# Reordering five engine programs of a two-layer block, with fewer transposes by DMA and more on TensorE

**Profiler page.** How to read it: one execution, slowest core, us unless ns; L and a number is a source line. 1 busy time by engine, 2 the same in 40 slices (tenths; PEclk the granted TensorE clock), 3 DMA queues, 4 the chain that set the end, 5 groups by cost and what they waited for, 6 DMA issues and landing times.

```text
span 377.0 us, 7835 instructions
## 1 busy us (share of the span) xinstructions
PE 361.0 (96%) x2538; PEld 340.6 (90%) x2538; DVE 302.5 (80%) x734; ACT 286.1 (76%) x766; POOL 253.8 (67%) x422
## 2 busy tenths in 40 slices
PE   7899899999999999999999999999999999999992
PEld 6799889999899989999899998999899997999992
DVE  4689768898878978799788988789787988758566
ACT  5987577868869688786868688786878866838763
POOL 5241347885588766887477865887578863378885
PEclk9999999999999999999999999999999999999998
DMA  8303998489965999579984999669994899468703
GB/s 268 109 3 162 234 247 245 118 259 284 271 208 174 258 294 289 157 234 239 300 286 105 275 288 273 192 210 239 302 287 119 271 254 256 172 186 231 195 30 111
DMA packets 61453, 81.39 MB, mean 216 GB/s; under 512 B 9445, under 2 KB 51173, under 8 KB 60517
## 3 DMA queue, kind: packets, MB, share of 16 engines
q1 hardware_dynamic: 56096, 65.95, 59.3%
q10 hardware_dynamic: 5316, 14.94, 16.2%
HBM read 41.16 MB, written 39.71 MB: 215 GB/s over the span
## 4 chain that ended last, share of the span: by engine, by line
PE 59%; DMA 17%; ACT 7%; POOL 5%; DVE 3%; POOLq 3%; issue 2%; ACTq 2%
PE bank L1093 37%; PE score L1093 19%; DMA x_turn<-x_kept 13%; DMA x_kept<-x_turn 3%; DVE xT_lo L1022 2%; POOL pT_lo L594 2%; ACTq L816 2%; POOLq L565 2%; POOLq L563 1%; ACT xn L666 1%; POOL yT_lo L599 1%; ACT xT_hi L807 1%; DMA p_turn<-in_L_attn_Wq_dram 1%; PE score L1195 1%; ACT xT_first L805 1%
## 5 line engine op out<-in xcount | busy, mean ns | idle before, releaser
L594 POOL TENSOR_TENSOR pT_lo<-p_turn,pT_hi 128x640 fp32r<-128x640 f32 (+7 forms) x60 | 87.8, 1473 | 21.5 <-ACT pT_hi L769 21.0
L1093 PE MATMUL bank<-v_hi,pT_lo 128*128 128x258 f32 x288 | 81.9, 285 | 2.0 <-POOL pT_lo L594 1.5
L1093 PE MATMUL bank<-v_lo,pT_hi 128*128 128x258 f32 x288 | 81.3, 282 | 0.0
L1093 PE MATMUL bank<-v_hi,pT_hi 128*128 128x258 f32 x288 | 81.0, 281 | 0.0
L548 POOL TENSOR_TENSOR o_rstd<-o_ss,minus_half 128x1 f32<-128x1 f32 x64 | 38.8, 611 | 48.7 <-ACT o_junk L824 48.6
L762 ACT ACTIVATE probs<-neg_scores,neg_max 128x128 f32<-128x128 f32 (+3 forms) x64 | 48.5, 770 | 17.8 <-DVE neg_max L989 12.1
L1093 PE MATMUL score<-xT_hi,g_lo 128*128 128x384 f32 (+4 forms) x176 | 61.8, 351 | 0.0
L1093 PE MATMUL score<-xT_hi,g_hi 128*128 128x384 f32 (+4 forms) x176 | 61.2, 348 | 0.0
L1093 PE MATMUL score<-xT_lo,g_hi 128*128 128x384 f32 (+4 forms) x176 | 61.1, 347 | 0.0
L989 DVE CUSTOM_DVE_ANT_0 neg_scores<-score,mask 128x128 f32<-128x128 f32 (+3 forms) x64 | 47.3, 746 | 14.7 <-PE score L1093 10.2
L1093 PEld LDWEIGHTS bank<-v_hi,pT_lo 128*128 128x128 f32 x288 | 54.4, 189 | 3.2 <-DVE y L1039 1.6
(11 more groups left out here) (120 smaller groups left out, 1014.0 us busy)
## 6 DMA issues: line engine op xcount, KB each, us to landing
x_sb<-in_L_attn_x_dram SPq DMA_DIRECT2D x32, 256.0 KB, 3.5
out_dram<-f_sb SPq DMA_DIRECT2D x31, 256.0 KB, 5.5
p_kept<-p_turn SPq DMA_DIRECT2D x8, 960.0 KB, 6.3
p_turn<-p_kept SPq DMA_DIRECT2D x32, 240.0 KB, 4.8
x_kept<-x_turn ACTq DMA_DIRECT2D x7, 1024.0 KB, 4.9
x_turn<-x_kept ACTq DMA_DIRECT2D x28, 256.0 KB, 6.0
p_kept<-p_turn SPq DMA_DIRECT2D x8, 704.0 KB, 3.1
p_turn<-p_kept SPq DMA_DIRECT2D x32, 176.0 KB, 5.6
```

The costliest lines, as they stand in the source:

```text
L594: nc.gpsimd.tensor_tensor(p_half(pT_lo, b, n), p_quads(n), p_half(pT_hi, b, n).bitcast(f32), ALU.subtract).then_inc(p_lo_ready, 1)
L1093: last = nc.tensor.matmul(dst, l, r, start=(i == 0), stop=(i == len(passes) - 1))
```

**Timings so far.**

| | before |
|---|---|
| median of three runs | 379.63 us (379.14 to 379.83) |
| profiled execution | 379.14 us, span 377.0 us |
| TensorE matmuls busy | 361.0 us (96%), 2538 instructions |
| VectorE busy | 302.5 us (80%) |
| ScalarE busy | 286.1 us (76%) |
| GpSimd busy | 253.8 us (67%) |
| DMA traffic | 81.39 MB, mean 216 GB/s |
| granted TensorE clock | 0.997 |

**Task.**

```python
q, k, v = x @ Wq, x @ Wk, x @ Wv
scores = jnp.einsum('bsd,btd->bst', q, k)
scores = jnp.where(causal_mask[None, :, :], m_inf, scores)
attn = jax.nn.softmax(scores * dim_k ** (-0.5), axis=-1)
out = jnp.einsum('bst,btv->bsv', attn, v) @ Wo
...
idx = jnp.argmax(jax.nn.log_softmax(logits) + gumbel)
out = jnp.einsum('btd,de->bte', x, W[idx]) + b[idx]
...
x = L0_attn_x
x = x + _layernorm(attention(_layernorm(x)))
x = x + _layernorm(ffn(_layernorm(x)))
```

**Patch.** The lists of all engines are reordered. In the first batch T0 to T3 go from TensorE to the DMA way. In the middle batches Y2 goes from the DMA way (N2, J2) to TensorE, X2 and X3 of the next batch move to the start of its list, D0 comes ahead of O0 in ScalarE's list, and F2' and F3' come ahead of O0 on TensorE. In the last batch T0 to T3, T6, T7 and Y0 go from the DMA way to TensorE, and F0 comes ahead of O6. The third group of warming matmuls has 17 in place of 23. A bound in a wait of step N, which served only N0 of the last batch, is dropped.

```diff
@@ -70,36 +70,36 @@
 
 
 
-    PE_FIRST = """I0 C0 I1 C1 C2 A0 X0' X1' I2 X2' G0' G1' X3' A1 S0 S1 G2' S2 G3' S3 I4 T0 T1 S4 S5 T2 T3 S6 V0 S7 V1 O0
-        O1 O2 V2 O3 V3 O4 G0 G1 O5"""
-    ACT_FIRST = """C0 I0 H0' H1' A0 X0' X1' H2' I1 X2' I2 H3' G0' G1' X3' C1 A1 I3 E0 G2' I4 G3' E1 H0 E2 H1 T0 H2 E3 T1 E4
-        E5 T2 H3 W0 V0 E6 T3 I5 V1 O0 D0 E7 O1 O2 O3 P4 V2 V3 X0 X1 P5 O4 X2 X3"""
-    DVE_FIRST = """L0' K0' I0 L1' K1' C1 C2 C3 L2' K2' I1 L3' X0' K3' X1' A0 I2 X2' G0' G1' X3' L0 M0 K0 L1 L2 I3 M1 A1 G2'
-        M2 K1 G3' L3 K2 I4 M3 B0 K3 B1 M4 M5 T0 Q4 Q5 T1 B2 B3 M6 T2 V0 Q6 M7 T3 V1 R0 Q7 R1 N0 I5 V2 R2
-        X0 X1 R3 V3 X2"""
-    POOL_FIRST = """L0' L1' L2' L3' L0 L1 L2 L3 C0 C1 C2 C3 P4 P5 C4"""
-    SP_FIRST = """A0' A1' A2' I0 A3' P2 Q2 P3 Y0 Q3 J0"""
-    PE_ORDER = """S0 S1 S2 S3 G2' G3' O6' O7' S4 F0' S5 V0 S6 Y3' F1' V1 S7 O0 F2' O1 F3' V2 V3 O2 O3 O4 G0 G1 O5"""
-    ACT_ORDER = """G0' G1' N0' O5' E0 N1' E1 P6' P7' G2' E2 E3 J0' G3' O6' N2' O7' H0 J1' N3' E4 J2' H1 F0' E5 P0 P1 H2 H3
-        V0 P2 W0 P3 Y3' F1' V1 E6 O0 D0 E7 O1 P4 V2 P5 V3 F2' X0 X1 O2 O3 X2 F3' O4 X3"""
-    DVE_ORDER = """G0' G1' X3' M0 M1 Q0 N1' R4' R5' N2' Q1 M2 M3 Q2 L0 Q3 G2' G3' K0 R6' L1 L2 K1 K2 R7' M4 B0 F0' Q4 M5 L3
-        K3 Q5 B1 B2 B3 M6 F1' Z0' V0 Y3' Z1' V1 M7 F2' R0 Q6 Q7 R1 F3' V2 N0 V3 X0 X1 Z2' R2 X2 R3 Z3'"""
-    POOL_ORDER = """N0' C5' P6' P7' J0' C6' L0 C7' L1 J1' J2' L2 L3 P0 U0' P1 N1' P2 N2' U1' N3' P3 C0 C1 P4 P5 U2' C2 C3
-        U3' C4"""
-    SP_ORDER = """A0' Y1' A1' Y2' A2' P0 J1' P1 J2' A3' Q0 Q1 P2 Q2 P3 Z0' Y0 Z1' Q3 Z2' J0 Z3'"""
-    PE_LAST = """G2' G3' S0 S1 S2 S3 S4 S5 S6 O6' S7 O7' F0' V0 V1 F1' O0 O1 F2' V2 V3 Y3' O2 O3 O4 O5 Y1 F3' O6 Y2 O7 F0
-        Y3 F1 Y4 F2 F3 F4"""
-    ACT_LAST = """G0' G1' O5' G2' P6' G3' E0 N0' E1 N1' E2 N2' E3 E4 P7' J0' J1' E5 O6' P0 P1 E6 O7' E7 J2' P2 P3 V0 F0'
-        V1 O0 P4 F1' O1 P5 N3' V2 V3 F2' O2 Y3' N0 O3 O4 P6 P7 O5 Y1 F3' N1 J0 O6 Y2 O7 N2 N3 Y3 F0 Y4
-        F1 N4 F2 F3 F4"""
-    DVE_LAST = """R4' X3' N1' G0' G1' R5' G2' M0 M1 G3' M2 N2' M3 Q0 Q1 Q2 M4 Q3 M5 M6 Q4 Q5 M7 R6' Q6 R7' Q7 F0' V0 V1
-        F1' Z0' R0 F2' R1 N0 V2 V3 Y3' Z1' Z2' R2 R3 R4 F3' R5 Y1 Y2 Z3' R6 R7 F0 Y3 F1 Y4 F2 Z0 Z1 F3
-        Z2 F4 Z3 Z4"""
-    POOL_LAST = """C5' N0' P6' P7' J0' J1' P0 P1 C6' N1' C7' N2' J2' P2 P3 U0' C0 U1' C1 P4 P5 U2' N3' C2 C3 C4 P6 C5 P7
-        U3' J0 C6 N0 C7 N1 N2 N3 U0 U1 N4 U2 U3 U4"""
-    SP_LAST = """Y1' J1' P0 Y2' P1 Q0 P2 J2' Q1 Q2 P3 Q3 Y0 Z0' Z1' Z2' J0 Z3' Z0 Z1 Z2 Z3 Z4"""
-
-    WARM = (22, 11, 23)
+    PE_FIRST = """I0 C0 I1 C1 A0 X0' X1' C2 I2 G0' G1' X2' S0 S1 A1 X3' S2 S3 G2' G3' I4 V0 S4 S5 V1 S6 O0 S7 O1 V2 O2 V3
+        O3 G0 G1 O4 O5"""
+    ACT_FIRST = """C0 I0 H0' H1' A0 X0' X1' I1 H2' I2 G0' G1' X2' H3' I3 C1 X3' E0 E1 A1 H0 E2 I4 G2' G3' E3 H1 H2 H3 V0 W0
+        I5 P0 E4 E5 V1 P1 O0 D0 P2 E6 O1 E7 V2 O2 P3 V3 X0 X1 O3 P4 P5"""
+    DVE_FIRST = """L0' K0' I0 L1' K1' C1 I1 L2' K2' L3' A0 X0' X1' C2 I2 K3' C3 G0' G1' X2' L0 M0 L1 M1 K0 L2 L3 K1 X3' M2
+        Q0 I3 A1 K2 Q1 Q2 B0 M3 G2' K3 G3' I4 Q3 B1 B2 B3 M4 M5 Q4 Q5 V0 V1 M6 M7 R0 Q6 Q7 R1 V2 N0 X0
+        X1 V3 R2 R3 G0 I5 G1"""
+    POOL_FIRST = """L0' L1' L2' L3' L0 L1 L2 L3 P0 P1 P2 C0 C1 C2 P3 C3 P4 P5"""
+    SP_FIRST = """I0 A0' A1' A2' A3' P0 Q0 P1 Q1 P2 Q2 P3 Y0 Q3 J0 A0"""
+    PE_ORDER = """S0 S1 S2 S3 G2' G3' O6' O7' S4 Y2' S5 F0' S6 V0 V1 F1' Y3' S7 F2' F3' O0 O1 V2 V3 O2 O3 O4 G0 G1 O5"""
+    ACT_ORDER = """G0' X2' G1' O4' N0' N1' X3' O5' E0 P6' E1 P7' E2 G2' G3' E3 J0' N2' O6' O7' H0 J1' Y2' E4 N3' H1 E5 H2
+        P0 H3 V0 W0 V1 P1 F0' E6 P2 P3 Y3' F1' D0 E7 O0 O1 P4 V2 P5 V3 X0 X1 O2 O3 F2' F3'"""
+    DVE_ORDER = """M0 R4' M1 X2' X3' M2 N1' R5' Q0 Q1 M3 G2' Q2 L0 Q3 G3' K0 L1 L2 K1 R6' K2 R7' M4 B0 Y2' Q4 M5 L3 K3 Q5
+        B1 B2 B3 F0' M6 V0 F1' V1 Q6 Y3' M7 F2' Z0' F3' Q7 R0 V2 R1 N0 V3 X0 X1 Z1' R2 R3 Z2' G0 Z3' G1"""
+    POOL_ORDER = """C4' N0' C5' P6' P7' J0' L0 C6' C7' L1 J1' L2 L3 N1' N2' P0 U0' P1 P2 P3 N3' U1' C0 C1 P4 P5 C2 C3 U2'
+        U3'"""
+    SP_ORDER = """Y1' A1' A2' P0 J1' P1 A3' Q0 Q1 P2 Q2 P3 Z0' Y0 Q3 J0 Z1' Z2' A0 Z3'"""
+    PE_LAST = """S0 S1 S2 T0 G2' S3 G3' O6' T1 T2 Y2' S4 O7' F0' S5 V0 T3 S6 F1' O0 S7 O1 V1 Y3' V2 F2' F3' O2 O3 Y0 V3
+        O4 T6 O5 F0 T7 O6 Y1 Y2 O7 F1 Y3 F2 Y4 F3 F4"""
+    ACT_LAST = """G0' X2' G1' O4' X3' O5' E0 P6' P7' G2' T0 E1 E2 G3' O6' E3 J0' T1 N0' Y2' E4 T2 N1' N2' O7' F0' J1' N3'
+        E5 T3 V0 O0 F1' O1 V1 Y3' N0 V2 E6 P4 F2' P5 O2 F3' Y0 O3 E7 V3 O4 T6 O5 T7 F0 O6 Y1 N1 N2 N3 Y2
+        O7 Y3 F1 Y4 N4 F2 F3 F4"""
+    DVE_LAST = """X2' M0 R4' X3' R5' M1 M2 T0 G2' M3 N1' G3' R6' T1 M4 Y2' T2 Q4 F0' R7' M5 Q5 V0 T3 F1' M6 Z0' M7 R0 R1
+        V1 Y3' F2' V2 F3' Z1' R2 Y0 R3 V3 Z2' R4 Z3' T6 R5 F0 T7 Z0 R6 Y1 Y2 F1 R7 Y3 F2 Y4 Z1 F3 F4 Z2
+        Z3 Z4"""
+    POOL_LAST = """C4' C5' P6' P7' C6' J0' N0' N1' C7' J1' U0' N2' C0 U1' C1 N3' P4 C2 P5 C3 U2' U3' C4 C5 N0 U0 C6 N1 N2
+        N3 C7 U1 N4 U2 U3 U4"""
+    SP_LAST = """Y1' J1' P2 Q2 Z0' Z1' Z2' Z3' Z0 Z1 Z2 Z3 Z4"""
+
+    WARM = (22, 11, 17)
 
     AHEAD = {"W": 1, "R": 1, "A": 2}
 
@@ -1043,7 +1043,7 @@
                         for t in range(t0, t1):
                             added = Job(b, "O", t)
                             dve.wait_ge(bank_drained[added.bank], added.used + 1)
-                        dve.wait_ge(x_turned, min(b.count(NP, n + 1), NP * (B - 1)))
+                        dve.wait_ge(x_turned, b.count(NP, n + 1))
                         turned = y_slot(n).rearrange("p (q k t s) -> p t k q s", q=QUADS, k=KC, t=2)
                         for t in range(t0, t1):
                             last = nc.vector.transpose(turned[:, t % 2], y[:, t, :].rearrange("p (k q a) -> p k q a", k=KC, q=QUADS))
```

**Estimate beforehand.** TensorE was taken to bound the kernel nearly everywhere. Added work of 4.9 us, less 4 (middle stalls), 1.5 (first batch) and 1 (tail), gave minus 1.6 us: 378.0 us forecast, range 374.5 to 381.5.

**After the run.** New time over old: 1.0053, so slower.

The changed kernel takes 381.88 us (median of 4 runs, 381.63 to 382.50) against 379.73 us for the kernel before in the same comparison. The ratio is 1.0053, 95% interval 1.0027 to 1.0079: 0.5% slower. The profiled execution after took 380.77 us with a span of 379.0 us, where before it was 379.14 and 377.0 us, so the spans differ by 2.0 us.

What follows compares the result with a forecast made beforehand.

Steps and rivals of the forecast that it cites:

- The price of the added work: On TensorE: 47 more transposes at 0.11 us each, 5.2 us, less some 0.3 us for six fewer warming matmuls: plus 4.9 us.
- The gain in the middle batches: TensorE's once-per-batch waits for xT_lo mostly vanish, with D0 ahead of O0 and F2', F3' filling TensorE: minus 4 us.
- The first batch: In the first batch, TensorE's waits for pT_lo and xn, 2.5 us together, can shrink as S0 starts earlier: minus 1.5 us.
- The tail: After TensorE's part of the chain, 8.7 us to the end: F0 finished earlier leaves less behind O7, minus 1 us.
- The way named for the other side: x_turn load stays late, stalls remain, only added transposes count: about 382 us; chance of slower by over 0.2%: 0.27.

**Why the prediction was wrong.**

The kernel got 2.15 us slower (379.73 to 381.88 us), where 378.0 us and a faster kernel were forecast. The main cause of the slower time is work added to an engine that has no slack: the last batch's new lists put 33 more transposes on TensorE, and these lists alone make the kernel before take 381.85 instead of 379.79 us. That work was in the forecast. What turned its sum from -1.6 to +2.0 us was the first batch, whose new lists were to give 1.5 us and cost about 1.6 us instead: with the old ones put back the changed kernel takes 380.25 us. The middle batches give the same amount back. On one chip, with the old first and the new last lists, the kernel takes 381.85 us with the old middle lists and 380.25 us with the new ones.

In the two traces the terms of the sum come out like this: added work +4.9 us by the price of a transpose, middle batches -4.9, first batch +2.7, tail -0.7, together 2.0 us.

- **The price of the added work was right.** 47 more transposes at 0.11 us less six warming matmuls, 4.9 us, were forecast. 33 transposes that nobody reads, added to the last batch of the kernel before, lengthened its last stretch from 64.48 to 68.10 us, 0.11 us each. A transpose's own record is 0.27 us long; the difference is overlap with its neighbours. The Trainium skill, page "TensorE: Matmul & The Clock Gate", Part 4 (PE-mode transpose), gives about 275 ns for a 128x128 transpose of bf16 within a kernel. The length of the record here, of a float32 transpose, agrees (273 ns); the 0.11 us by which a packed stream grows is what had to be counted.
- **The gain in the middle batches was about right in size, wrong in its reason.** Minus 4 us was forecast, because the load of the next x, issued behind the first output tile's squares on ScalarE, now comes ahead of them. In the traces the middle stretch went from 257.41 to 255.13 us although 24 transposes (2.6 us) came in, so 4.9 us of lost pace came back and no wait is left; by the times above it is 1.6 + 2.6 = 4.2 us. But that one move alone, made in the kernel before, gave 380.14 against 379.28 us: the load can't leave before its store has landed (5.0 us behind the store's issue, 4.96 us before), and the wait moved from xT_lo (3.9 us) to y (3.7 us). Nor did moving Y2 to TensorE alone help (383.27 us). What the traces show is an earlier store. In the middle batches of the kernel before it is issued 22.9 us behind the batch's first score tile, in the changed kernel 22.1 us, with the way from there to the landing as long as before (12.9 to 13.8 us). Y2 gives TensorE 0.44 us more to do in the meantime. The two together are 1.2 us, more than the lost pace of each batch (some 0.7 us). With the load's move alone the store stayed at 22.9 us, with Y2 alone it came at 23.4 us. In ScalarE's new list two roundings of probabilities (P1, P2) and a step of the linear layer (F0') stand behind the store and no longer ahead of it; whether these moves bring the 0.7 us wasn't tried. That the earlier load does no harm here may be because F2' and F3' now stand ahead of the first output tile, so that ScalarE may wait for the store without making y late; that pair of moves by itself wasn't tried either.
- **The first batch was the failed step of the sum.** The prediction took 1.5 us off: the waits for pT_lo and xn were to shrink as S0 starts earlier, and no new wait was put in. S0 does start earlier, 18.04 in place of 18.65 us, and the old waits up to batch 1 shrank by 1.9 us. But waits of 4.5 us that were new or longer came in, so that TensorE waits 8.0 us in place of 5.4 us. 1.4 us of work left this batch, and S0 of the next batch still starts 1.34 us later: 2.7 us of new idle time, an error of 4.2 us in this term. Some 1.8 us of it is early, net of the waits that went: the first weight product waits 0.9 us, the first product of x 0.6 us, and with the second weight product A1 moved behind S1, S0 waits 1.1 us for g_lo, the low part of the projected keys. Some 0.9 us is the next x: its store is issued 3.05 us earlier, at 31.91 us, yet the load lands only about 0.5 us earlier, at 47.1 us, a trip of 15.2 us in place of 12.7 us, and TensorE waits 2.1 us for xT_lo. In the old order the product O4, of the probabilities and values of tile 4, stands ahead of that wait. Here it stands behind, and couldn't have filled it: its probabilities landed at 49.9 us. This is not one odd trace. In the six traces with the old first lists the trip is 12.7 to 13.7 us and the wait at most 0.9 us, in three with the new ones 14.8 to 16.1 us and 1.6 to 2.1 us. The probabilities of tiles 0 to 3 now share the DMA engines with the trip (from 28 to 50 us these moved 5.45 MB in 2750 packets, before 4.80 MB in 1727); with those four back on TensorE the load landed at 45.6 us, but another wait of 4.0 us opened and the kernel took 385.20 us. How the 1.6 us in the kernel's time divide between the early steps and the trip stays open.
- **The tail gave about what was forecast, but not from the end.** Minus 1 us was forecast since less is left behind the last output tile. The new last lists cost 1.0 us less than 33 idle transposes in the traces (67.05 against 68.10 us). The stretch behind TensorE's part of the chain did not shrink: 9.5 us in place of 8.7 us.
- **The way named for the other side gave the right time for another reason.** About 382 us was named if the load of x stays late and the stalls stay. In the middle batches they went entirely; the time came out there because the first batch lost what the middle won.

The Trainium skill, page "VectorE: DVE Perf Modes", section "Rules for kernel authors", advises TensorE for a 128x128 transpose where the result may lie in PSUM. This case bounds that advice: before, TensorE was 96% busy, VectorE 80% and the DMA engines 57% over the last stretch, and the transposes moved to TensorE in the last batch cost 2.1 us.

**What to carry to other kernels.**

Work moved onto the engine that is packed costs its full pace, wherever it stands, and must be paid for by a wait that really ends later than everything else; look for a second wait just behind the one you remove. When several stages are reordered at once, close the ledger by stage at the same instruction in both traces (here 1.34 - 2.28 + 2.94 = 2.0 us), and try the stages one by one: the middle lists gave 1.6 us and the last ones cost 2.1 us. By difference the new middle lists alone should take about 378 us; that is an estimate, and no run has them alone. A first batch has DMA latency and setup in its way, so that an earlier start of one step says little about when the next batch begins. When waits are counted as saved, ask which new ones the moved steps open. When a load comes late, look at its store first: in the middle batches here the load left 4.9 to 5.4 us behind its store, with its issue moved ahead or not, and it came earlier only with an earlier store.

**What the runs showed that was not expected.**

- A buffer shared by two streams couples them far from where the steps stand: with Y2 back on the DMA way the kernel took 392.7 to 393.6 us, 11 to 12 us more than the changed kernel, for 24 transposes less. The releaser that the profile named, VectorE, was done 0.8 us before ScalarE went on; GpSimd ended 0.08 us before.
- In the first batch an earlier store did not mean an equally early load: 3.05 us earlier at the store's issue was 0.5 us at the load's landing. The DMA engines were full from 35 to 50 us in both kernels (share 1.00 after, 1.02 before).
- TensorE's clock can fall behind a stall. With the transposes of the first tiles put back in the changed kernel, TensorE waited 4.0 us for one tile of probabilities, and from 57 to 60 us the granted clock was 0.56 on the mean. It also fell to 0.57 (50 to 53 us) in the trace with Y2 alone on TensorE and to 0.51 (51 to 54 us) in one with Y2 back on the DMA way; these two have the latest S0 of batch 1, at 56.86 and 58.32 us. In the changed kernel, which waits 2.1 us there, it stayed at 1.00.
